# Reordering the prologue of a gated cross-attention and local-attention kernel on eight cores

**Profiler page.** The page is one execution under the profiler, slowest core; times in us unless marked ns, Lnnn a source line. Parts: engine busy times, 40 slices in busy tenths (PEclk is TensorE's granted clock), DMA queues, the critical chain, the costliest instruction groups (busy, mean ns, idle before and its releaser), DMA issues.

```text
span 297.6 us, 5622 instructions; the slowest of 8 cores (291.5 to 297.6 us)
## 1 busy us (share of the span) xinstructions
PE 257.2 (86%) x1932; PEld 223.3 (75%) x1932; DVE 202.4 (68%) x603; ACT 165.6 (56%) x395; POOL 131.8 (44%) x139
## 2 busy tenths in 40 slices
PE   0759499858899999989977999989999989968996
PEld 0637389646778888878976988768888879957986
DVE  0367537796977778895749547769686898574661
ACT  1226912454879696957443543768787968521430
POOL 1034994354758585692051025283848573012000
PEclk9999979999999999999969999999999999996999
DMA  6999850000000000050020000620000000000101
GB/s 88 237 315 318 246 148 0 0 2 1 4 0 11 0 11 0 13 211 11 15 66 0 1 2 0 211 74 0 11 3 9 2 9 12 0 12 0 35 0 55
DMA packets 9763, 15.89 MB, mean 53 GB/s; under 512 B 1454, under 2 KB 7483, under 8 KB 9736
## 3 DMA queue, kind: packets, MB, share of 16 engines
q1 hardware_dynamic: 9592, 15.40, 18.0%
q0 software_dynamic: 144, 0.13, 0.4%
HBM read 14.35 MB, written 0.66 MB: 50 GB/s over the span
## 4 chain that ended last, share of the span: by engine, by line
PE 58%; DVE 15%; ACT 10%; issue 7%; POOL 5%; DMA 3%; SPq 1%; DVEq 0%; ACTq 0%; POOLq 0%
PE ps L1024 11%; PE ps L1171 8%; PE ps L1044 6%; PE ps L1099 6%; PE ps L1181 6%; PE ps L1082 5%; PE ps L1117 4%; PE ps L1070 4%; DVE ps L1618 3%; ACT probs L742 3%; DMA ident<-ident 2%; PE ps L1108 2%; POOL qTs L480 2%; ACT hidh L822 2%; ACT pT L750 2%
## 5 line engine op out<-in xcount | busy, mean ns | idle before, releaser
L535 POOL TENSOR_TENSOR rn<-ssum,minus_half 128x8 f32<-128x8 f32 x21 | 34.5, 1642 | 61.8 <-DVE ssum L1452 61.8
L1024 PE MATMUL ps<-attn_hi_sb,xT 128*128 128x512 f32 x128 | 44.9, 406 | 2.1 <-DVE kL L1499 1.5
L742 ACT ACTIVATE probs<-probs,minus_max 128x256 f32<-128x256 f32 x80 | 39.8, 499 | 8.8 <-DVE minus_max L1511 8.8
L1511 DVE CUSTOM_DVE_ANT_0 probs<-ps,mask_sb,rn 128x256 f32<-128x256 f32 x80 | 33.8, 481 | 6.4 <-PE ps L1070 6.4
L1171 PE MATMUL ps<-hnTh,w_hi 128*114 128x256 f32 (+3 forms) x96 | 30.4, 317 | 3.9 <-DVE hnTl L1610 2.8
L1024 PEld LDWEIGHTS ps<-attn_hi_sb,xT 128*128 128x128 f32 x128 | 24.1, 188 | 8.8 <-ACT kH L734 1.7
L1171 PE MATMUL ps<-hnTh,w_lo 128*114 128x256 f32 (+3 forms) x96 | 29.7, 309 | 0.0
L1171 PE MATMUL ps<-hnTl,w_hi 128*114 128x256 f32 (+3 forms) x96 | 29.6, 308 | 0.0
L1024 PE MATMUL ps<-attn_lo_sb,xT 128*128 128x512 f32 x64 | 25.2, 394 | 0.0
L1044 PE MATMUL ps<-ident,rot 128*128 128x128 f32 x168 | 21.8, 276 | 3.6 <-ACT sq L720 3.4
L822 ACT ACTIVATE hidh<-ps 114x256 fp32r<-114x256 f32 (+3 forms) x24 | 10.5, 439 | 24.6 <-DVE ps L1618 24.6
(11 more groups left out here) (165 smaller groups left out, 671.0 us busy)
## 6 DMA issues: line engine op xcount, KB each, us to landing
attn_w<-wqkv SPq DMA_DIRECT2D x2, 1536.0 KB, 10.3
w_flat<-w SPq DMA_DIRECT2D x2, 1364.0 KB
tab<-tables SPq DMA_DIRECT2D x2, 768.0 KB, 14.3
w_in<-w SPq DMA_DIRECT2D x2, 570.0 KB
xq<-x_seq SPq DMA_DIRECT2D x8, 128.0 KB, 6.8
attn_w<-wo SPq DMA_DIRECT2D x2, 512.0 KB, 9.9
rows<-rows SPq DMA_DIRECT2D x1, 769.0 KB, 8.9
state<-x_own SPq DMA_DIRECT2D x1, 768.0 KB, 16.1
```

What stands on the lines that cost most here:

```text
L535: pool.tensor_tensor(rn[:, t % 2, c], ssum[:, n % 2, c], minus_half[:, 0:H], ALU.pow).then_inc(inverted, 1)
L742: act.activation(probs[:, a, i, :], probs[:, a, i, :], ACT.Exp, scale=-1.0, bias=minus_max[:, t % 2, h:h + 1], accum_out=lsum[:, t % 2, h: ...
L1024: mm = pe.matmul(bank[:, :], xT[:, a, c, at:at + P], wqkv_s[b][:, c, i * INNER:(i + 1) * INNER], start=(c == n == 0), stop=(c == DC - 1 an ...
L1511: dve.tensor_tensor_reduce(out=probs[:, a, i, :], in0=score_of(a, i), in1=mask, scale=rn[:, t % 2, H + h:H + h + 1], scalar=-MASKED, op0=A ...
```

**Old kernel.**

- time, median of 2 runs: 301.83 us (301.11 to 302.55)
- the profiled execution's own time: 299.42 us
- its span, slowest core: 297.6 us (eight cores 291.5 to 297.6)
- busy TensorE / VectorE / ScalarE / GpSimd: 257.2 / 202.4 / 165.6 / 131.8 us
- TensorE busy, 30 to 40 us: 5.34 of 10 us
- TensorE busy, 60 to 70 us: 5.56 of 10 us
- TensorE busy, 90 to 100 us: 9.92 of 10 us

**Task.**

```python
# x (4, 1024, 256), context (4, 77, 256)
qh, kh, vh = (heads16(layernorm(s @ w) * g + b) for s, w in ((norm(x), wq), (ctx, wk), (ctx, wv)))
q_prime = relu(qh) + 1e-6
k_prime = (relu(kh) + 1e-6) * mask
kv  = einsum('bhnd,bhne->bhde', k_prime, vh * mask)
z   = 1 / (einsum('bhnd,bhd->bhn', q_prime, k_prime.sum(-2)) + 1e-6)
att = einsum('bhnd,bhde,bhn->bhne', q_prime, kv, z).reshape(b, -1, 256)
x   = x + tanh(g_xattn) * layernorm(att @ dense_w + dense_b)
y   = norm(x)
for l in range(2):                       # 8 heads of 64, window 128, with the window before
    q, k, v = split(shift_token(y) @ wqkv[l])
    q, k = rotary_xpos(l2norm(q) * qs, l2norm(k) * ks)
    y = y + local_attention(q, k, v) @ wo[l]
    y = y + gated_gelu_ffn(layernorm(shift_token(y)))
x   = x + tanh(g_ffn) * y
```

**Change tried.** In the prologue all four input pairs are transposed and copied ahead of the first normalised queries. ScalarE's relu writes back to PSUM, and VectorE adds eps while it copies to SBUF, in place of GpSimd. GpSimd's and ScalarE's rounding and splitting of the attention weights are put in another order, and VectorE splits the value weights. TensorE sets two pairs of the dense bias ahead of the last product and the third inside the dense layer, and runs 10, 15 and 3 filler products where there were 12 in one place. The third pair's centring and residual come before the first step. The transposed rotated keys lie in a bank of their own; the next key projection no longer waits for their rounding and splitting, and the second half of the weighing stands ahead of the key transpose.

```diff
         def kT_bank(t):
-            return ps[5] if t else ps[2]
+            return ps[3] if t else ps[2]
...
 # GpSimd
-            def add_eps(k):
-                pool.wait_ge(relu_ready, DC * (k + 1))
-                part = qTs[:, :, XG * k:XG * (k + 1), :]
-                pool.tensor_scalar(part, part, EPS6, None, ALU.add).then_inc(qprime_ready, 1)
             rstd_and_shift("lnq", 0)
             rstd_and_shift("lnq", 1)
-            add_eps(0)
             rstd_and_shift("lnq", 2)
-            add_eps(1)
             rstd_and_shift("lnq", 3)
...
+            add_beta((0, 1))
             split_attn(0, (1,))
-            add_eps(2)
-            add_eps(3)
-            add_beta((0, 1))
-            split_attn(0, (0,))
             scale_tables(0, slice(0, 2), tab_ready)
             add_beta((2, 3))
-            split_attn(0, (2,))
...
             inverse_std("lno", 1, rs_done["lno"])
+            split_attn(0, (0,))
             add_beta((4, 5))
...
 # ScalarE
-                    act.activation(qTs[:, c, k * XG:(k + 1) * XG, :],
-                                   xqT_bank(k)[:, c * D:(c + 1) * D].rearrange("p (j t) -> p j t", j=XG),
+                    act.activation(xqT_bank(k)[:, c * D:(c + 1) * D],
+                                   xqT_bank(k)[:, c * D:(c + 1) * D],
                                    ACT.Relu, bias=col("q_beta", c), scale=col("q_gamma", c)).then_inc(relu_ready, 1)
...
             x_in(1)
+            x_in(2)
+            x_in(3)
             q_in(0)
-            x_in(2)
             q_in(1)
             q_out(0)
-            x_in(3)
             q_in(2)
             q_out(1)
-            act.wait_ge(d_small, 16)
-            act.activation(mask_sb[:, :, :, :], mask_sb[:, :, :, :], ACT.Copy, scale=-1.0).then_inc(mask_ready, 1)
-            act.wait_ge(d_rows, 16)
-            act.activation(tanh_g[:, :], row("gates", 2), ACT.Tanh).then_inc(tanh_done, 1)
-            round_attn(0, 0, 2)
             q_in(3)
             q_out(2)
             q_out(3)
-            round_attn(0, 2, 3)
-            round_output(0)
+            act.wait_ge(d_rows, 16)
+            act.activation(tanh_g[:, :], row("gates", 2), ACT.Tanh).then_inc(tanh_done, 1)
+            round_attn(0)
+            act.wait_ge(d_small, 16)
+            act.activation(mask_sb[:, :, :, :], mask_sb[:, :, :, :], ACT.Copy, scale=-1.0).then_inc(mask_ready, 1)
...
+            round_output(0)
...
 # TensorE
                 for t in range(T):
+                    if t == 2 * YG:
+                        set_dense_b(2)
...
+            transposes_x(2)
             queries(1)
-            transposes_x(2)
+            transposes_x(3)
+            queries(2)
             transposes_q(0)
-            queries(2)
-            transposes_x(3)
             key_values()
+            queries(3)
             transposes_q(1)
-            queries(3)
-            transposes_q(2)
             pe.wait_ge(key_values_ready, 1)
             attend(0)
+            transposes_q(2)
+            attend(1)
+            set_dense_b(0)
             transposes_q(3)
-            attend(1)
             attend(2)
+            set_dense_b(1)
             attend(3)
-            set_dense_b(0)
-            set_dense_b(1)
-            pe.wait_ge(att_ready, XG * 3)
-            set_dense_b(2)
+            keep_clock(10)
             transposes_att()
             dense()
...
                 if t > 1 or l:
-                    pe.wait_ge(k_hi, kv_before(l, t))
-                    pe.wait_ge(k_lo, kv_before(l, t))
+                    pe.wait_ge(khat_ready, kv_before(l, t))
                 project(l, t, 1, k_bank(t), k_proj)
...
+                weigh(l, t, 1)
                 transpose_k(l, t + 1)
-                weigh(l, t, 1)
...
-            keep_clock(12)
+            keep_clock(15)
             transpose_h(0, 0, None, 0)
             transpose_h(0, 1, None, 0)
+            keep_clock(3)
...
 # VectorE
+            def add_eps(k):
+                dve.wait_ge(relu_ready, DC * (k + 1))
+                dve.tensor_scalar(qTs[:, :, XG * k:XG * (k + 1), :],
+                                  xqT_bank(k)[:, :].rearrange("p (c j t) -> p c j t", c=DC, j=XG),
+                                  EPS6, None, ALU.add).then_inc(qprime_ready, 1)
...
             x_stats(1)
+            x_stats(2)
             context_stats()
             q_stats(0)
             context_centred()
             q_stats(1)
             context_features()
-            x_stats(2)
+            x_stats(3)
             q_stats(2)
             mask_key_values()
-            x_stats(3)
+            add_eps(0)
             q_stats(3)
-            dve.wait_ge(tanh_done, 1)
...
+            add_eps(1)
             divide(0)
+            add_eps(2)
             divide(1)
+            add_eps(3)
+            fold_gates()
             divide(2)
             divide(3)
...
-                if l == 0 and t == 1:
-                    residual(2)
...
+            split_attn(0, 2)
             y_stats(0)
...
             sum_k(0, 0)
+            centre(2)
             sum_k(0, 1)
...
             split_k(0, 1)
-            centre(2)
+            residual(2)
```

More of the change, by code:

```diff
@@ L600, in _ @@
                         rotate_keys(l, t)
-                        if l == 0 and t == 2:
-                            rstd_and_shift("lnf", 2)
                     if t == T - 1:
@@ L608, in _ @@
                     if l == 0 and t == 1:
+                        rstd_and_shift("lnf", 2)
                         scale_tables(0, slice(2, T), tab_ready)
@@ L937, in transposes_q @@
             def transposes_q(k):
-                pe.wait_ge(*((relu_ready, DC * (k - 1)) if k > 1 else (xT_ready, k + XG + 1)))
+                pe.wait_ge(*((qprime_ready, k - 1) if k > 1 else (xT_ready, k + XG + 1)))
                 for j in range(XG):
@@ L954, in attend, with keep_clock @@
                     mm.then_inc(attended, 1)
+            def keep_clock(count):
+                for _ in range(count):
+                    pe.matmul(ps[4][:, 0:P], ident[:, :], ones[:, :], start=True, stop=True)
             def transposes_att():
@@ L1112, in project_out @@
             def project_out(l, t):
-                pe.wait_ge(attn_lo_pool, 4 + 2 * l)
+                pe.wait_ge(attn_lo_pool, 3 + 2 * l)
                 pe.wait_ge(oTlo_ready, q_before(l, t) + 1)
@@ L1183, in contract @@
                 mm.then_inc(contracted, 1)
-            def keep_clock(count):
-                for _ in range(count):
-                    pe.matmul(ps[4][:, 0:P], ident[:, :], ones[:, :], start=True, stop=True)
-            keep_clock(12)
+            keep_clock(15)
             transpose_h(0, 0, None, 0)
             transpose_h(0, 1, None, 0)
+            keep_clock(3)
             pe.wait_ge(attn_lo_pool, 1)
@@ L1197, in _ @@
             project_q(0, 1)
-            pe.wait_ge(attn_lo_pool, 3)
+            pe.wait_ge(attn_lo, 1)
             project_v(0, 0)
@@ L1245, in _ @@
                 if more:
-                    pe.wait_ge(attn_lo, 2 * (l + 1))
-                    pe.wait_ge(attn_lo_pool, 4 + 2 * l + 1)
+                    pe.wait_ge(attn_lo, 1 + 2 * (l + 1))
+                    pe.wait_ge(attn_lo_pool, 3 + 2 * l + 1)
                     project_k(l + 1, 1)
@@ L1404, in scale_tables, with fold_gates @@
                 ins.then_inc(tab_ready, 1)
+            def fold_gates():
+                dve.wait_ge(tanh_done, 1)
+                for l in range(LAYERS):
+                    dve.tensor_scalar(row("qk_scale", HD, l * 2 * HD), row("qk_scale", HD, l * 2 * HD), -1.0, None, ALU.mult)
+                dve.tensor_scalar(gT[:, :], row("gamma", D), tanh_g[:, 0:1], None, ALU.mult)
+                dve.tensor_scalar(bT[:, :], row("beta", D), tanh_g[:, 0:1], None, ALU.mult).then_inc(folded, 1)
             x_stats(0)
```

**After the run.** Faster: a run takes 0.64% less time than it did.

The changed kernel takes 297.88 us (median of 43 runs, against 300.84 us for 42 runs of the kernel before). The ratio is 0.9936 with a 95% interval from 0.9916 to 0.9957, so it is faster by 0.6%, about 1.9 us; the two medians differ by 3.0 us. The profiled execution took 296.77 us, with spans of 290.5 to 295.0 us on its eight cores.

A forecast was written before the change was run, and what follows sets the result against it. The prediction took the prologue as bound by a chain of small handovers, not throughput, with VectorE's queue the limit after the change. Terms 4.8 - 1.4 + 1.5 - 0.4 = 4.5 us gained gave 297.3 us, range 293.0 to 300.3.

The forecast's parts named there:

- the residual in the gap: Before VectorE's first row maximum: its 2.05 us wait takes the third pair's statistics, some 2.3 us; about 1.5 us gained.
- an earlier centring: Ahead of the first step: the third pair's centring comes earlier and costs 0.4 us.
- The main cause: Prologue: GpSimd's eps adds, 1.58 us for one pair, make the last pair's inverse deviation wait, to 31.08 us.
- the next limit: Prologue: VectorE's one queue of four eps adds, the folding of the gates and four divisions ends near 37.7 us.
- The term of 4.8 us: Prologue: the attention transposes move from 42.9 to about 38 us, 4.8 us gained.
- The loss behind the dense layer: At the first state transpose: bias work near 1 us and 0.7 us more filler make TensorE late by about 1.4 us.
- In later steps the order matters little: Steps after the first: TensorE is nearly full, so the order matters little; no term in the sum.
- The rival named in the prediction: Eight steps: weighing before the key transpose delays key rounding 1 us each; 8 us lost, 305 us; slower given chance 0.05.

**Why the prediction held, and which steps of it failed.**

The prediction was 297.3 us, from four terms: 4.8 us gained up to the attention transposes, 1.4 us lost behind the dense layer, 1.5 us gained by the key bank and the residual in the gap, 0.4 us lost to an earlier centring. The measured 297.88 us lies close to it, but the gain is not 4.5 us: it is 1.9 us by the ratio, 2.5 us by the mean span of all cores and 3.0 us by the medians. That the time came out within 0.6 us is in part luck. The starting point of 301.83 us was a median of two runs, and 42 runs put it at 300.84, so an error of 1.0 us in the start hid as much of the error in the gain. The rest is in the terms.

**The main cause was read rightly.** GpSimd's eps adds held up the prologue. With the adds alone given back to GpSimd, and every new order kept, the kernel took 302.46 us, 4.6 us more than the changed one (4.3 us more in mean span), and a little more than the kernel before (ratio 1.005, interval 1.0012 to 1.0088). The attention transposes then started at 42.0 us (median of eight cores), against 41.5 in the kernel before and 36.9 to 38.4 in the six profiles with the adds on VectorE. The add costs little as work, 1.5 us against 0.69. What costs is its place in an in-order queue: the inverse deviation of the next pair stood behind it. With the adds back on GpSimd the last one began at 32.28 us on core 1, 2.2 us after its variance was ready at 30.03. In the changed kernel it began at 27.22 us, with GpSimd idle for 1.84 us before. The prediction also named VectorE's queue as the next limit, and so it is: on core 1 VectorE works without a wait from 31.44 us to the end of the last division at 36.21, and the transposes start at 36.26.

**The size of this term was too large.** The prediction placed the transposes at 38 us, which is where most profiles have them, but it counted from 42.9 us, the slowest core of one profile. The median core began at 41.5. The term of 4.8 us is nearer to 3.5 us.

**The loss behind the dense layer was right in kind.** Forecast 1.4 us, measured 1.0: from the start of the dense layer to the first state transpose it was 8.5 us before and 9.5 after, with TensorE at its filler when the state is ready. The filler is not pure loss, though. With 6 products in place of 15 the transpose came 1.0 us earlier, yet the kernel took 298.11 us and its mean span grew by 0.9 us. The stretch behind, from the first projection to the first scores, grew from 17.6 to 18.2 us, with more of it at half clock, and the mean granted clock over all runs was 0.977 in place of 0.981. By these numbers the filler buys back about what it costs, or more.

**The step that failed is the residual in the gap.** The prediction said that VectorE's wait of 2.05 us ahead of its first row maximum takes the third pair's residual and statistics, and that the first step, freed of them, is 1.5 us shorter, less 0.4 us for the earlier centring. So the stretch from the first projection to the second step's output projection should have shrunk by 1.1 us. On cores at full clock it was 37.8 us before and is 38.4 us now. Three things went otherwise.

- The gap was counted twice. The separate bank lets the key projection run early and the scores come 1.1 us sooner (17.6 against 18.7 us behind the first projection, when bank, waits and order alone are put back). That halves the gap into which the residual was put: with bank, waits and order new and the third pair's work left where it was, VectorE waited 1.06 us for the scores, not 2.05. With the bank, waits and order put back and the third pair's work in the gap, it still waited 0.69 us, and the work cost nothing there (7.3 us from the first scores to the first weighing). With both parts of the change that stretch is 8.2 us. About 0.2 us of it is the row maxima starting later. The larger part is GpSimd's: the third pair's inverse deviation held up its scaling of the tables until 68.59 us on core 1, and the scaling fell on VectorE's clip of the key sums, which took 0.93 us in place of 0.17. The prediction had put this move on GpSimd's queue at nothing.
- The 2.6 us of VectorE taken out of the first step were no limit of it. The step took 13.8 us with them and 13.7 without.
- What the bank brings ahead of the scores was used up before it could show. At full clock the first scores come 16.7 us behind the first projection before and 16.5 to 16.6 us after, and 17.5 us with bank, waits and order put back. The centring takes about 0.2 us of that. About 0.7 us more is the residual of the second pair, 1.58 us in place of 0.87 since GpSimd's addition of beta now runs beside it: VectorE's queue is full behind it, and TensorE's first transposes of rotated rows, which wait for that queue, come 8.75 us behind the first projection in place of 7.89. This is read from the traces; no run took the collision away.

With the third pair's work alone put back, the scores led to the weighing in 7.2 us, the step behind it still took 13.7, and the kernel took 295.96 us, with a mean span 1.1 us shorter. So moving that work was a loss of about 1 us where a gain was forecast.

The Trainium skill, SBUF — State Buffer, section "Who interferes with whom", says that a VectorE `tensor_scalar` in its two-port mode and a GpSimd instruction exclude each other for the whole length of the one that came first. The trace agrees: the small clip, SBUF to SBUF, began at 69.85 us and ended at 70.78, and GpSimd's scaling ended at 70.75; with the scaling moved away it took 0.17 us.

**"In later steps the order matters little" failed too.** With the second half of the weighing ahead of the key transposes, these start 2.27 us behind the query transposes in place of 1.15, so VectorE gets the rounded keys about 1.1 us later. The rival named in the prediction had such a delay fall on the scores in full, 8 us over eight steps. That did not happen. But VectorE's queue passes 0.3 us of it on in most steps: the split of the keys pushes the normalising and splitting of the output, and the row maxima stand behind those. The third step, from scores to scores, lasted 14.61 us with the new order and 14.29 with the old. With the keys alone transposed first again, the stretch from the first weighing to the first FFN product shrank from 53.9 to 52.8 us, the four steps of the second layer from 57.5 to 56.6, and the kernel took 296.1 us. The prediction put this at nothing; it is about 2 us over the two layers.

**The clock had no term.** Between 50 and 70 us six of eight cores of the changed kernel's profile were for a while at half clock, and three before. On such cores the stretch from the first projection to the first scores took 17.5 to 18.8 us, on the two others 16.5 and 16.6.

So the change is a gain of about 4 us from one part, eps on VectorE (mean span 297.7 us without it, 293.4 with it), and the other parts together lose about 2 (295.8 before, 297.7 with all of them but that one). The two largest of these losses are the third pair's place, about 1 us, and the order in the steps, between 1.7 and 2 us. With these two undone the mean span was 290.3 us and the kernel took 294.33 us, ratio 0.9777 to the kernel before.

**What to carry to other kernels.**

In a prologue of small handovers, look on each in-order queue for an instruction that waits for another engine and stands ahead of one that is ready: moving it is worth the wait it imposes, not its own length. Before work is put into an idle gap, ask whether another part of the same change closes that gap, and whether the place the work came from was on the path at all. Sum a forecast from the median core and more than one profile, where cores differ by 2 us at the same milestone.

**What the runs showed of the hardware.**

- A VectorE clip of 128x8 values took 0.93 us in place of 0.17 beside a GpSimd instruction between SBUF tensors. The residual's pair of instructions with two SBUF inputs took 1.58 us in place of 0.87, beside GpSimd's addition of beta (48.74 us and 48.43 us on core 1). The Trainium skill, SBUF — State Buffer, section "Who interferes with whom", says that a VectorE instruction with two SBUF inputs contends with a GpSimd one that reads SBUF. This pair of rows bears it out.
- Twelve bias passes took 3.67 us where the granted clock was 0.89 over 30 to 40 us and 0.94 over 40 to 50 us (core 1, kernel before), and 2.75 us on core 4, at full clock throughout.
- The new prologue moves the half clock more than it removes it. Between 30 and 40 us seven of eight cores were below 1.00 before and none after; between 50 and 70 us three cores were below 1.00 before and six after. With eps on GpSimd all eight were at 0.83 between 60 and 70 us. Over all cores and runs the mean granted clock rose from 0.977 to 0.981.
